# The maximum over partitions behind the FFN scale, taken by a matmul and a VectorE reduction instead of a POOL instruction

### What does this kernel compute?

```python
def _L0_ffn_ref(x, weight, ln_gamma, ln_beta):
    ...
    xn = (x - mu) * jax.lax.rsqrt(var + LN_EPS) * ln_gamma + ln_beta
    beta = jnp.mean(jnp.abs(weight))
    w_q = jnp.clip(ste_round(weight / (beta + EPS)), -1.0, 1.0)
    gamma = jnp.max(jnp.abs(xn))
    xq = jnp.clip(xn * QB / gamma, -QB + EPS, QB - EPS)
    y = jnp.einsum('bsd,du->bsu', xq, w_q)
    return y * (gamma * beta / QB)
...
xn = _layernorm(x, axis=-1)
x = x + _L0_attn_ref(xn, ...) + _L0_ffn_ref(xn, ...)
xn = _layernorm(x, axis=-1)
x = x + _L1_attn_ref(xn, ...) + _L1_ffn_ref(xn, ...)
```

### What was edited?

The POOL instruction is removed. VectorE multiplies the identity by the column of channel maxima into `dmax` (a tile that otherwise first serves in the second layer), TensorE multiplies that by a matrix of ones, so that every partition of PSUM holds all 128 maxima in a row, and VectorE takes the maximum of the row. The matmul stands in `sums_to_partitions`, the row maximum at the head of `ternary`, both in step 1.

```diff
-RMAX = bass.bass_isa.ReduceOp.max
...
+        dmax = frep
...
                 if has(t):
                     normalize(1)
-                if isinstance(t, int) and t == 0:
-
-                    pool.wait_ge(amax_ready, NQ + 1)
-                    pool.partition_all_reduce(fsc[:, 6:7], fsc[:, 5:6], P, RMAX).then_inc(gmax_ready, 1)
...
             def ternary():
-                dve.wait_ge(pe_pro, 7)
+                dve.wait_ge(pe_pro, 8)
+                dve.tensor_reduce(fsc[:, 6:7], ps[:, 6, P:2 * P], AX.X, ALU.max).then_inc(gmax_ready, 1)
                 dve.tensor_scalar(fsc[:, 10:11], ps[:, 6, 0:1], 1.0 / (C * C), None, ALU.mult).then_inc(tern_step, 1)
-                dve.wait_ge(pe_pro, 8)
                 dve.tensor_copy(binT[:], ps[:, 6, 1:4]).then_inc(binT_ready, 1)
...
                     dve.tensor_reduce(fsc[:, 5:6], fsc[:, 1:5], AX.X, ALU.max).then_inc(amax_ready, 1)
+                    dve.wait_ge(amax_ready, NQ + 1)
+                    dve.tensor_scalar(dmax[:], ident[:], fsc[:, 5:6], None, ALU.mult).then_inc(amax_ready, 1)
...
                 pe.wait_ge(act_pro, 7)
                 pe.wait_ge(wabs_ready, 1)
+                pe.wait_ge(amax_ready, NQ + 2)
+                pe.matmul(ps[:, 6, P:2 * P], ones[:], dmax[:], start=True, stop=True)
                 pe.matmul(ps[:, 6, 0:1], ones[:], fsc[:, 0:1], start=True, stop=True).then_inc(pe_pro, 1)
...
                 else:

+                    pe.wait_ge(gmax_ready, 1)
                     pe.wait_ge(tern_step, 1)
                     pe.wait_ge(binT_ready, 1)
```

### What did one profiled run look like?

One profiled execution on the slowest core, in us unless ns is written; L12 is line 12 of the kernel. 1 busy time (PEld: TensorE's weight loads), 2 busy tenths in 40 slices (PEclk: granted clock), 3 DMA queues, 4 the chain that ended last, 5 costly groups with the idle time before them and its releaser, 6 DMA issues.

```text
span 907.1 us, 13693 instructions
## 1 busy us (share of the span) xinstructions
PE 813.0 (90%) x3255; PEld 344.4 (38%) x3255; DVE 818.4 (90%) x1161; ACT 795.6 (88%) x1868; POOL 185.9 (20%) x243
## 2 busy tenths in 40 slices
PE   5667999999976899999999999999999999999996
PEld 4556788778852222213122222212213122222212
DVE  6764999999986799999999999999999999999996
ACT  3883788777875799999999999999999999999996
POOL 4412554455442010110101101010110101101010
PEclk9997999999995555555555555555555555555555
DMA  6000113131314000000000000000000000000000
GB/s 169 1 1 1 28 27 48 26 61 26 48 35 84 8 5 12 0 12 7 4 12 0 12 7 4 7 4 12 0 12 7 4 12 0 12 7 4 12 0 6
DMA packets 45391, 16.69 MB, mean 18 GB/s; under 512 B 35383, under 2 KB 44988, under 8 KB 45244
## 3 DMA queue, kind: packets, MB, share of 16 engines
q1 hardware_dynamic: 45372, 16.47, 8.7%
HBM read 10.70 MB, written 5.77 MB: 18 GB/s over the span
## 4 chain that ended last, share of the span: by engine, by line
ACT 38%; issue 26%; PE 24%; DVE 7%; DMA 2%; SPq 1%; ACTq 1%; POOL 1%; DVEq 0%; POOLq 0%
ACT ps L578 24%; PE ps L1205 9%; ACT sp L560 9%; DVE lnm L855 5%; PE ps L1305 2%; PE ps L1182 2%; PE ps L1165 2%; PE ps L1153 2%; PE ps L1296 2%; PE ps L1289 1%; DMA xqf<-scr_k 1%; ACT pTs L475 1%; PE ps L1134 1%; ACT xkT L668 1%; PE ps L1197 1%
## 5 line engine op out<-in xcount | busy, mean ns | idle before, releaser
L855 DVE TENSOR_REDUCE lnm<-ps 128x1024 f32 (+1 forms) x512 | 587.1, 1214 | 29.1 <-PE ps L1205 24.9
L578 ACT ACTIVATE ps<-ps,lnm 128x1024 f32<-128x1024 f32 x512 | 556.9, 1088 | 26.3 <-DVE lnm L855 24.0
L1205 PE MATMUL ps<-kst,xnT 48*128 48x512 bf16 x768 | 411.4, 614 | 33.4 <-ACT ps L578 7.7
L1205 PEld LDWEIGHTS ps<-kst,xnT 48*128 48x128 bf16 x768 | 64.4, 108 | 390.9 <-ACT ps L578 347.6
L1205 PE MATMUL ps<-xqf,xnT 48*128 48x512 bf16 x256 | 161.3, 630 | 0.0
L444 POOL TENSOR_TENSOR fT<-fT,lnm 128x32 f32<-128x32 f32 x16 | 3.9, 246 | 490.0 <-ACT ps L578 490.0
L560 ACT ACTIVATE sp<-sp,z 128x128 f32<-128x128 f32 x256 | 99.0, 395 | 1.9 <-DVE z L834 1.7
L578 ACT ACTIVATION_READ_ACCUMULATOR ps<-ps,lnm (+1 forms) x512 | 99.5, 194 | 0.0
L405 POOL TENSOR_TENSOR sp<-sp,z 128x512 f32<-128x512 f32 x64 | 65.3, 1041 | 115.5 <-DVE z L843 115.5
L560 ACT ACTIVATION_READ_ACCUMULATOR sp<-sp,z 128x1 f32 x256 | 49.7, 194 | 0.0
L1134 PE MATMUL ps<-xqf,wqT 128*128 (+1 forms) x256 | 35.5, 296 | 10.8 <-POOL win L374 10.4
(11 more groups left out here) (160 smaller groups left out, 723.2 us busy)
## 6 DMA issues: line engine op xcount, KB each, us to landing
xnT<-scr_q SPq DMA_DIRECT2D x32, 96.0 KB, 2.2
scr_k<-parts SPq DMA_DIRECT2D x16, 96.0 KB, 1.9
scr_q<-parts SPq DMA_DIRECT2D x16, 96.0 KB, 1.9
kst<-scr_k SPq DMA_DIRECT2D x3, 384.0 KB
xs<-in_L_attn_x SPq DMA_DIRECT2D x4, 256.0 KB, 3.1
biasm<-in_alibi SPq DMA_DIRECT2D x1, 1024.0 KB, 5.6
scr_q<-parts SPq DMA_DIRECT2D x16, 64.0 KB, 1.7
out<-x SPq DMA_DIRECT2D x16, 64.0 KB, 1.6
```

Of the source, the lines that this page charges most:

```text
L578: act.activation(bank(b, 2), bank(b, 2), ACT.Exp, bias=col(lnm), accum_out=col(lz)).then_inc(l_slots, 1)
L855: dve.tensor_reduce(lnm[:, bass.ds(t, 1), i:i + 1].rearrange("p a b -> p (a b)"), bank(b, 2), AX.X, ALU.max, negate=True).then_inc(l_max, 1)
L1205: last = pe.matmul(ps[:, b + n, :], qst[0:ROWS, h, :], rhs, start=True, stop=True)
```

### How fast was the old version?

| | |
|---|---|
| time, median of 3 runs | 907.21 us (906.97 to 907.85) |
| the profiled execution: span | 907.1 us |
| busy: PE, DVE, ACT, POOL | 813.0, 818.4, 795.6, 185.9 us |
| POOL's maximum over partitions (L424) | one instruction, 0.38 us |
| engines in the chain that ended last | ACT 38%, issue 26%, PE 24%, DVE 7% |

### Did it help?

New time over old: 0.9895, so faster.

| | before | after |
|---|---|---|
| time, median | 907.14 us (906.97 to 907.85, 4 runs) | 897.83 us (896.94 to 899.15, 4 runs) |
| ratio after to before | | 0.9895, 95% interval 0.9881 to 0.9909 |
| span of the profiled execution | 907.1 us | 896.4 us (its own time: 898.24 us) |
| busy: PE, DVE, ACT, POOL | 813.0, 818.4, 795.6, 185.9 us | 810.1, 819.0, 794.9, 185.1 us |

The medians differ by 9.3 us, the two profiled spans by 10.7. The spans of 25 later executions of the kernel before ran from 904.5 to 907.8 us, with a median of 905.8. The profiled one of before is among the longer ones, so about a microsecond of the difference between the two traces is probably chance and not the change's.

What follows compares the result with a forecast made beforehand. The prediction took a chain through POOL to bound the kernel there. An 8.9 us earlier projection plus up to 1.8 us from a warm clock made 10.7, taken as 10 for ScalarE: 897.2 us, range 894.5 to 902.5.

Steps and rivals of the forecast that it cites:

- Both stretches go with the instruction: On POOL around its cross-partition maximum: the issue stretches of 5.82 us before and 7.40 us after were expected to vanish.
- The next condition is the bias addition of tile 1, and the projection starts near 64.7, 8.9 us earlier: Projection of tile 2 on TensorE: would wait for VectorE's bias addition, done at 64.3, and start near 64.7, not 73.55.
- The added row maximum costs about 0.29 us on VectorE; the rest is in slack: VectorE ahead of tile 1's bias addition: row maximum takes about 0.29 us; diagonal and extra matmul fall in slack.
- The projection runs on a warm clock, up to 1.8 us more: TensorE's projection of tile 2: 16 matmuls took 3.78 us against 2.02 one tile later; ends up to 1.8 us sooner still.
- ScalarE's exponentials hold the gain at 10 rather than 10.7: ScalarE, busy with tile 1's exponentials until 69.4, cannot follow quite that far; gain taken as 10 us, not 10.7.
- The clock could fall earlier in the work and turn the gain into a loss: TensorE near the first layer's end, about 272 us: half clock could add about 20 us, ending near 917; slower: chance 0.06.
- The steady cycle passes the gain on: Tiles behind the projection of tile 2 run in a steady cycle, expected to pass on the gain, taken as 10 us.

### Why the kernel became faster, and how far the prediction saw it

The kernel gained 9.3 us (907.14 to 897.83) because POOL's instruction no longer stands in POOL's stream. Around its 0.38 us of work POOL stood still for 5.82 us before it and 7.40 after it, and the window copy of tile 2, for which TensorE's projection waited 10.40 us, came next in that stream. With the instruction put back at its old place and its result unused, the changed kernel took 908.25 us, against 907.60 for the kernel before in the same runs: the whole gain was gone. With the same instruction placed where POOL idles anyway, the stretches came again (5.70 and 7.23 us) and the time was 897.05 us, no longer than without it. So it is the stall at that place that costs, not the stall as such, and not the way the maximum is taken.

The stretches belong to a change of the kind of instruction. With a second such instruction right behind the first, the kernel before paid 5.47 us once ahead of the pair and 6.74 once behind it, and took 908.49 us. In the Trainium skill, the GPSIMD Engine Reference (section 2.1, Instruction dispatch) says that the first call of a freshly loaded kernel on this engine pays an extra load of about 6 us that no instruction in the profile shows. The trace agrees for the stretch ahead, with 5.47 to 5.82 us over the runs, and each stretch, the one behind too (6.69 to 7.75 us), begins with a pair of MODIFY_POOL_CONFIG records on POOL's sequencer: by these records, going over and going back each begin with a change of configuration. What POOL does in the microseconds that follow, the traces do not show, nor whether a second going-over in the same execution would pay again.

Point by point:

- *Both stretches go with the instruction.* Right. The window copy started at 58.30 us in place of 73.11.
- *The next condition is the bias addition of tile 1, and the projection starts near 64.7, 8.9 us earlier.* Right: 64.25 us, released by the bias addition, 9.3 earlier. How early is in part chance: the projection of tile 1, the same work in both kernels, took 1.95 us in this trace and 3.08 in that of before. With POOL's instruction added to the changed kernel where POOL idles, it took 3.24, and there the projection of tile 2 started at 65.59, 8.0 us earlier than before.
- *The added row maximum costs about 0.29 us on VectorE; the rest is in slack.* Its size was right: 0.28 us. That it delays the bias addition did not hold in the trace of the changed kernel, where VectorE stood idle for 0.85 us behind it, waiting for transposes on TensorE, which ran on a slow clock (1.97 us against 1.09 before). In the trace with POOL's instruction added in its idle time these transposes took 1.09 us, and the chain of waits runs through the row maximum with 0.20 us. A kernel without any maximum over partitions took 897.44 us, 0.4 below the changed one, within the noise.
- *The projection runs on a warm clock, up to 1.8 us more.* The trace bears it out: 2.02 us in place of 3.78, with a granted clock of 1.00 in place of 0.50. That the end of the kernel owes 1.8 us to it was not isolated by a run. With 34 useless matmuls ahead of the projection in the kernel before, TensorE still stood idle for 2.18 us; the clock fell again while the projection ran, and the time (907.35 us against 907.77) did not move beyond its interval.
- *ScalarE's exponentials hold the gain at 10 rather than 10.7.* This step failed. ScalarE did lag: it was busy with them until 69.2 us and took up the values of tile 2 at 69.12, 9.4 us earlier than before (78.50), though TensorE had them ready 11.3 us earlier. But this did not hold up the rest. The chain of waits after the change runs through TensorE's projections and transposes from 64 to 75 us, and the transpose of tile 0's normalised rows started 11 us earlier (74.5 for 85.5 us). That 10 us lies nearer to the measured 9.3 than 10.7 does is therefore luck: the two traces differ by 10.7, and the times of 25 executions of the kernel before by 3.3 among themselves.
- *The clock could fall earlier in the work and turn the gain into a loss.* It did not. It fell with the end of the first layer as before: the mean granted clock from 260 to 270 us was 0.67, where before it was 0.61 from 270 to 280, and the last tile of that layer came 10.4 us earlier.
- *The steady cycle passes the gain on.* Right: the lead at the transpose of the normalised rows was 11.0 us at tile 0, still 10.9 at tile 13, and 10.4 at the last, tile 15; at the end of the span it was 10.7. Over the last two tiles single executions differ by a microsecond: with POOL's instruction issued twice in the kernel before, tile 13 came only 0.3 us earlier than in the trace of before, and tile 15 came 1.4 us earlier.

One more thing was shown that the prediction did not consider. Moving POOL's instruction behind the window copy, without taking it out, brought only 2 us (905.56 us): the projection was freed, but the next user of POOL, the normalisation of tile 1, started at 74.65 in place of 67.17, and TensorE waited there instead, 5.00 us. Here, freeing the first wait in the chain was worth only the distance to the next instruction that stood behind the same stall.

### What carries over to other kernels?

Price a rare instruction by the idle time on both sides of it in its engine's stream, not by its own length: here 0.38 us stood for 13.6. Then ask what comes next in that stream and who waits for it; the same stall cost 10 us in one place and nothing that could be measured in another. Where it can't be taken out, put it where its engine idles. Several of them may share one stall side by side, as two did here; two that stand apart were not tried. The table Engine selection (section 4.1) of the GPSIMD Engine Reference in the Trainium skill names GPSIMD for reductions along partitions; for this maximum of 128 values, at this place, the measurement decides otherwise, with 0.29 + 0.49 + 0.28 us on other engines and 9.3 us gained.

### What did the runs show of the hardware?

- POOL stands still for 6.7 to 7.8 us after its partition reduction before the next ordinary instruction starts, longer than ahead of it (5.5 to 5.8), in every run that held the instruction.
- TensorE's clock is not in the same phase in each execution. The projection of tile 1 took from 1.95 to 3.57 us over these traces, each time from about 47.5 to 49 us on. In the trace of the changed kernel the granted clock was 1.00 from 47 to 50 us (2.4 GHz); in that with POOL's instruction added in its idle time it was 0.50 (1.2 GHz). So a difference of a microsecond between two single traces need not come from a change.
- Useless matmuls did not hold the clock in the one run that tried them. After 7.86 us of them and 2.18 us of idle time, the granted clock was 0.50 from 76 to 78 us, with the real work under way, and groups of matmuls that usually take 0.60 us took 1.06. A filler that reaches up to the real work was not tried.
